# A decoder kernel's offset layer: adding the two value products of a pair on POOL ahead of the identity sum on PE

### What does this kernel compute?

```python
OFFSETS = sorted(set(range(33)) | {48, 64, 96, 128, 192})      # 38 offsets
q, k, v = split(x @ qkv_w.T + qkv_b)                            # 16 heads of 8
for i, o in enumerate(OFFSETS):
    qk = einsum('bhnd,bhnd->bhn', q, shift(k, o))
    lg = qk * inv * (1.0 + qs[..., i]) + pos_bias[i]
p = softmax(stack(logits), axis=-1)                             # over the 38 offsets
out = 0
for i, o in enumerate(OFFSETS):
    out = out + p[..., i][..., None] * shift(v, o)              # the part that changes
out = out * if_gain
out = out_flat * sigmoid(x @ gate_w.T + gate_b) @ out_w.T + out_b
```

### What does the change do?

In `o_values` POOL adds the second block of a pair to the first, in place, once DVE has written them; PE then waits for POOL in place of DVE, and adds one block per pair in place of two. A new signal, `pv_added`, stands between POOL and PE. DVE's product and its wait for a free product buffer (`pv_used`) stay as they were. Four spans of this layer in the planner's table change; the spans of the other stages hold the same values as before and are only moved in the file.

```diff
-        ("stats", "o"): 6.05, ("norm", "o"): 1.51, ("turn_norm", "o"): 2.27, ("o_project", "o"): 1.88,
-        ("o_scores", "o"): 1.73, ("o_turn", "o"): 0.52, ("o_max", "o"): 1.2, ("o_norm", "o"): 2.02,
+        ("stats", "o"): 6.05, ("norm", "o"): 1.63, ("turn_norm", "o"): 2.2, ("o_project", "o"): 1.88,
+        ("o_scores", "o"): 1.73, ("o_turn", "o"): 0.45, ("o_max", "o"): 1.2, ("o_norm", "o"): 2.32,
...
+        pv_added = signal("pv_added", [(b, k, half) for _, b, k in during("o_values") for half in range(2) if (k, half) in OPAIRS])
...
-                    pe.wait_ge(pv_ready.s, pv_ready.at(b, k - 1, half))
-                    for u in range(2):
-                        mm = pe.matmul(banks_t[:, acc, 0:SEQ], ident, value_prod(lane, k - 1, half)[:, u, :],
-                                       start=(k == 1 and half == 0 and u == 0), stop=((k - 1, half) == OPAIRS[-1] and u == 1))
-                    mm.then_inc(pv_used.s, 1)
+                    pe.wait_ge(pv_added.s, pv_added.at(b, k - 1, half))
+                    pe.matmul(banks_t[:, acc, 0:SEQ], ident, value_prod(lane, k - 1, half)[:, 0, :],
+                              start=(k == 1 and half == 0), stop=(k - 1, half) == OPAIRS[-1]).then_inc(pv_used.s, 1)
...
-            emit = {"stats": inverse_root, "chunk": second_half}
+            def add_pairs(s, b, k):
+                lane = stream_of(s, b)
+                for half in range(2):
+                    if (k, half) in OPAIRS:
+                        after(pv_ready, b, k, half)
+                        pair = value_prod(lane, k, half)
+                        pool.tensor_tensor(pair[:, 0, :], pair[:, 0, :], pair[:, 1, :], ALU.add).then_inc(pv_added.s, 1)
+
+            emit = {"stats": inverse_root, "o_values": add_pairs, "chunk": second_half}
```

More of the change, by code:

```diff
@@ L185 @@
 ENDS = {(f, e): step for f in EXPERTS for _, e, _, _, _, last, step in PIECES[f] if last}
[L189 to L194, removed]
+SPAN = {
+        "stats": 5.5, "norm": 1.3, "turn_norm": 1.2, "project": 2.2, "split": 9, "begin": 0, "max": 1.3,
+        "split_max": 1.5, "turn_max": 4, "core": 1.3, "back": 2.6, "turn": 1.4, "out": 2, "cross_project": 2.5,
+        "cross_khat": 2.5, "cross_scores": 2.8, "cross_turn": 2.5, "cross_out": 3, "logits": 1.2, "chunk": 1.5,
+        "select": 2, "o_project": 2.5, "o_scores": 2.9, "o_turn": 0.9, "o_max": 1.6, "o_norm": 1.8, "o_back": 0.9,
+        "o_values": 1.4, "o_out": 3,
[2 rows of a table added]
         ("stats", "a0"): 2.2, ("norm", "a0"): 0.16, ("turn_norm", "a0"): 1.2, ("project", "a0"): 2.92,
```

### Where does the old version spend its time?

How to read it: one execution, slowest core, us unless ns; L and a number is a source line. 1 busy time by engine, 2 the same in 40 slices (tenths; PEclk the granted TensorE clock), 3 DMA queues, 4 the chain that set the end, 5 groups by cost and what they waited for, 6 DMA issues and landing times.

```text
span 4171.4 us, 77110 instructions
## 1 busy us (share of the span) xinstructions
PE 3472.2 (83%) x27060; PEld 2580.5 (62%) x27060; DVE 2871.5 (69%) x8713; ACT 1567.4 (38%) x3422; POOL 836.3 (20%) x2836
## 2 busy tenths in 40 slices
PE   3666678888788789999999999976799998897667
PEld 1333467767444678888666666654688886454346
DVE  4776478888678456666888888856444445886566
ACT  1555554554355224444211111124433333453443
POOL 2111256676111220000001000011100000111123
PEclk8998579999899679999999999988899999998889
DMA  3111000000221000000010000011000001211110
GB/s 115 45 43 26 1 1 12 1 1 11 79 52 44 1 1 9 1 1 1 1 43 1 1 1 1 8 31 44 15 1 1 1 1 32 51 48 38 44 39 20
DMA packets 163957, 90.56 MB, mean 22 GB/s; under 512 B 48662, under 2 KB 160278, under 8 KB 162934
## 3 DMA queue, kind: packets, MB, share of 16 engines
q1 hardware_dynamic: 162570, 70.97, 6.9%
q10 hardware_dynamic: 1008, 14.65, 0.9%
HBM read 27.97 MB, written 2.30 MB: 7 GB/s over the span
## 4 chain that ended last, share of the span: by engine, by line
PE 49%; DVE 26%; issue 7%; POOL 6%; ACT 6%; SPq 4%; DMA 2%; DVEq 0%; ACTq 0%; POOLq 0%
PE banks L967 10%; PE banks L948 8%; PE banks L950 8%; SPq L1918 3%; DVE negm L1439 3%; PE banks L1064 3%; ACT work L1094 2%; PE banks L849 2%; POOL work L1841 2%; DVE negm L1436 2%; ACT work L1131 2%; PE banks L1052 2%; PE banks L825 1%; DVE k_stack L1788 1%; PE banks L662 1%
## 5 line engine op out<-in xcount | busy, mean ns | idle before, releaser
L967 PEld LDWEIGHTS banks<-weights,work 128*128 128x128 f32 (+1 forms) x4096 | 599.0, 196 | 109.8 <-DVE work L1664 36.8
L967 PE MATMUL banks<-weights,work 128*128 128x128 f32 (+1 forms) x4096 | 630.9, 284 | 28.3 <-ACT work L1200 21.9
L948 PE MATMUL banks<-xnT,weights 128*128 128x256 f32 x1984 | 616.0, 395 | 24.8 <-ACT work L1200 21.1
L1826 POOL TENSOR_SCALAR rstd<-var 128x2 int32<-128x2 int32 (+1 forms) x192 | 38.0, 198 | 2967.3 <-DVE var L1336 2965.2
L1131 ACT ACTIVATE work<-banks 128x384 f32<-128x384 f32 (+1 forms) x896 | 426.1, 536 | 371.0 <-PE banks L754 120.6
L950 PE MATMUL banks<-xnT,weights 128*128 128x256 f32 x1856 | 563.6, 386 | 0.0
L1094 ACT ACTIVATE work<-banks 128x512 f32<-128x512 f32 (+3 forms) x432 | 219.5, 515 | 634.7 <-PE banks L1019 412.7
L950 PEld LDWEIGHTS banks<-xnT,weights 128*128 128x128 f32 x1856 | 360.7, 194 | 51.3
L948 PEld LDWEIGHTS banks<-xnT,weights 128*128 128x128 f32 x1984 | 321.1, 196 | 49.1 <-ACT work L1200 24.2
L1685 DVE SCALAR_TENSOR_TENSOR x<-banks,gates,x 128x128 f32<-128x128 f32 x960 | 287.9, 344 | 57.9 <-PE banks L967 46.3
L1841 POOL TENSOR_SCALAR work<-work 128x256 f32<-128x256 f32 x256 | 293.0, 1144 | 141.7 <-ACT work L1198 128.4
(11 more groups left out here) (256 smaller groups left out, 6510.0 us busy)
## 6 DMA issues: line engine op xcount, KB each, us to landing
q_stack<-work SPq DMA_DIRECT2D x480, 64.0 KB, 2.0
k_stack<-work SPq DMA_DIRECT2D x288, 64.0 KB, 2.0
q_stack<-in_rows_q SPq DMA_DIRECT2D x100, 64.0 KB, 2.2
weights<-in_packed ACTq DMA_DIRECT2D x1, 4226.0 KB, 13.7
weights<-in_packed ACTq DMA_DIRECT2D x1, 3932.0 KB, 14.2
weights<-in_packed ACTq DMA_DIRECT2D x1, 3168.5 KB, 13.5
k_stack<-work SPq DMA_DIRECT2D x192, 16.0 KB, 1.8
q_stack<-negmT SPq DMA_DIRECT2D x160, 12.0 KB
```

What stands on the lines that cost most here:

```text
L948: mm = pe.matmul(ps[:, 0:SEQ], w(f"{f}_w1")[:, c * P:(c + 1) * P], xnT[:, lane, :], start=True, stop=True)
L967: mm = pe.matmul(banks_t[:, acc, t * P:(t + 1) * P], hid[p0:p1, lane, chunk % 3, t * P:(t + 1) * P], w(f"{f}_w2")[p0:p1, chunk * P:(chunk ...
```

### How long did it take before?

| | before |
|---|---|
| median of 3 runs | 4171.1 us (4167.09 to 4178.86) |
| the profiled execution's own time | 4173.23 us |
| span of the profiled execution | 4171.4 us |
| PE busy over the span | 3472.2 us (83%) |
| DVE busy over the span | 2871.5 us (69%) |
| ACT busy over the span | 1567.4 us (38%) |
| POOL busy over the span | 836.3 us (20%) |
| granted TensorE clock, mean | 0.918 |
| identity sums of this layer (L1064), first to last start | 2047.8 to 2764.6 us |

### What did the forecast say?

The prediction took PE as the offset layer's first limit, with DVE 11% behind. From 4171 us it took 45 us for halved identity sums and added 12 us for waits and interference: 4138 us, range 4095 to 4185 us.

### Did it help?

The edit cost 1.0% of the run time.

| | before | after |
|---|---|---|
| median | 4169.1 us (4 runs, 4164.66 to 4178.86) | 4215.57 us (4 runs, 4199.82 to 4224.99) |
| the profiled execution's own time | 4173.23 us | 4224.99 us |
| its span | 4171.4 us | 4223.2 us |
| PE busy | 3472.2 us | 3413.3 us |
| POOL busy | 836.3 us | 1068.2 us |

The kernel became slower: the ratio is 1.0104, 95% interval 1.0069 to 1.014, which is 29 to 58 us. The forecast was 4138 us, with 4095 to 4185 us as its range.

The account below looks back on a forecast made before the run.

Parts of the forecast that it names:

- PE is the first limit of the layer, DVE stands 11% behind: Offset layer: PE busy 194.8 of 200 us at the full clock, DVE 172.1, so PE limits first.
- Halving the identity sums gives back half of their share of the chain of waits, 45 us: PE's identity sums in the offset layer: half of their 12.6% of the chain, 6.3% of about 720 us, saves 45 us.
- The floor that the prediction took from DVE's busy share: Offset layer: 720 us times 172/200 is 619 us, leaving some 100 us of room for the saving.
- The moved spans count as nothing: Four spans of the offset layer in the planner's table: their move was counted as nothing.
- One addition takes about 1 us, within 0.2 and 1.14: Each of 304 POOL additions of 128x256: about 1 us, some 300 us of POOL work in 720, no limit by volume.
- 10 to 15 us for waits and mutual hindrance: Offset layer: PE waiting when DVE is late or POOL is inside a root, plus DVE-POOL interference; 12 us in the sum.
- PE's clock stays at its full level: Offset layer: PE's busy time was read at the full clock; the sum has no term for a lower one.
- The strongest way to the slower side: DVE-to-PE loop, 160 steps: a 1.1 us addition each, 170 us half hidden, giving 4210 us; slower by over 0.3%: chance 0.19.

### Why was the prediction wrong?

The forecast was 4171 us, less 45 us for half of the identity sums on PE, plus 12 us for waits and for the meeting of DVE and POOL: 4138 us. The measured 4215.6 us are 46 us to the other side. The table puts the kernels in a row, each with more of the change than the one above. The kernels of the third and fourth row leave the second offset of each pair out of the sum, and serve for their time alone. The fifth row differs from the fourth in two things, PE's waits and the order of the root, so its 17 us are the sum of both. The root is the inverse root of a unit's variance, 13 small operations on POOL; the new spans are the four changed numbers in the planner's table. Time is the median; layer is the time from the first to the last value copy (the DVE instruction that copies a unit's values into the padded buffer) in the trace.

| kernel | time, us | ratio to before (95%) | layer, us |
|---|---|---|---|
| before | 4169.1 | | 678.4 |
| + new spans | 4151.9 | 0.9959 (0.9944 to 0.9974) | 666.9 |
| + PE adds one block per pair | 4129.8 | 0.9904 (0.9887 to 0.992) | 647.0 |
| + POOL's additions, with nothing of PE's waiting for them | 4150.0 | 0.996 (0.9946 to 0.9974) | 659.6 |
| + PE waits for them; inverse root in four parts | 4167.0 | 0.9996 (0.9983 to 1.0009) | 678.2 |
| + inverse root in one piece (the change) | 4215.6 | 1.0104 (1.0069 to 1.014) | 716.5 |

**The main cause.** POOL works its instructions in order, and the change put the additions that PE waits for into the same order as the inverse root of each unit's variance, which holds POOL for 5.3 us. Once per unit, PE idles 4.5 us at an identity sum (13 of 16 units; 3.3 to 3.9 us in two of the last), then DVE idles 3.5 to 4.3 us for want of PE's next results. Cutting the root into four parts between the additions, with all the work kept, brought the kernel from 4215.6 to 4167.0 us; leaving its twelve Newton operations out brought it to 4171.6 us. So 44 to 49 us, each good to some 15 us, hang on this one place in POOL's order, 38 us of them by the length of the layer, and without it the change would have been no slower than before. In the layer 25 us of the 38 are waits of PE for POOL (116.4 us in the change, 91.0 us with the root in parts), and up to 15 us are PE's matmuls at a lower clock. All this is with the new spans: with the old ones put back alone, root in one piece, the kernel took 4181.6 us and the wait was 2.9 us.

Point by point:

- *PE is the first limit of the layer, DVE stands 11% behind.* Right as a reading, but the second limit was too near for the saving to be worth much.
- *Halving the identity sums gives back half of their share of the chain of waits, 45 us.* This step failed in size. With PE's saving alone, on the new spans, the kernel fell from 4151.9 to 4129.8 us: 22 us. A share of the chain says what a line holds now, not what takes its place: PE's waits for DVE's products at these sums rose to 61.7 us (0.2 us with the new spans alone), DVE was busy 184 of 200 us, and the granted clock fell from 1.00 to 0.97. The floor that the prediction took from DVE's busy share, 619 us of 720, was not reached: with PE's saving alone the same stretch, first to last identity sum, lasted 675 us.
- *The moved spans count as nothing.* Wrong. Alone they make the kernel 17 us faster (4151.9 us); with the additions in place they make it 34 us slower (4181.6 us with the old spans). With the old spans the wait at the root is 2.9 us, with the new ones 4.5 us.
- *One addition takes about 1 us, within 0.2 and 1.14.* Within the bounds, and shorter: 0.73 us in the median, 0.79 to 0.81 us in the mean. POOL's 237.7 us of additions are no limit by volume. The Trainium skill, GPSIMD Engine Reference, section 3.1, gives 4497 ns for an f32 `tensor_tensor` add of 2048 elements, 2.2 ns each; an estimate from it, by length alone, is 0.56 us for 256 elements. The trace has 0.73 us, 0.17 us more.
- *10 to 15 us for waits and mutual hindrance.* This is the step that turned the sign. In its place the runs show three terms: 20 us with the additions off PE's path, where POOL and DVE meet; 17 us more when PE waits for them (mostly 0.4 to 1.3 us at a time) with the root in parts; and 49 us for the root in one piece. By the length of the layer they are 12.6, 18.6 and 38.3 us. The prediction named the root, but counted only its busy time, 4 us per unit, where it holds POOL for 5.3 us from its first operation to its last. It priced the wait as 1 us or more somewhere, not as 4.5 us of PE, then DVE's idle time, in nearly every unit.
- *PE's clock stays at its full level.* The prediction took this for granted. PE's idle time of 4.47 us is followed by a stretch at a lower granted clock, 0.67 over 5 us in one unit and 0.50 in the next. Added up over the layer's groups, PE's matmuls are busy 700.3 us in the change and 685.3 us with the root in parts, so the clock holds at most some 15 of the 44 to 49 us.
- *The strongest way to the slower side: one addition of 1.1 us in the loop of each of 160 steps, 4210 us.* The time came out near that by luck, the reason is mostly another one: additions in ordinary steps cost 17 us; a single collision per unit costs 49.

What stays open: why the new spans cost 34 us with the additions in (4181.6 us with the old ones, 4215.6 us with the new), beyond the longer wait at the root; how the missing half of PE's saving splits between DVE and the clock; and how the 20 us of POOL's additions off the path split. DVE's score products took 15 us longer, and POOL's root also delays the copy that waits for it, but no run took one of them away alone.

### What carries over to other kernels?

Before work is moved to an idle engine, list what else that engine has in its order and for how long it holds it. Its busy share (20% here) says nothing of that: one 5 us block per 46 us, ahead of a result on which PE waits, cost twice what the halved identity sums saved (49 and 22 us). If the move is still wanted, break the long block up between the short ones. And when a line's share of the chain is used to price a saving, look how near the second engine is: with DVE 86% busy, the saving came out at half of its share.

### What did the runs show of the hardware?

- A DVE instruction with two inputs from SBUF holds up POOL, and is held up by it. POOL's first two operations of a root, on two columns, take 1.09 and 1.05 us beside DVE's score products, and 0.19 to 0.20 us otherwise; a pair of additions takes 2.39 us beside the score products and 2.02 us beside another such DVE instruction (the subtraction of the maximum from the logits), and 1.41 us otherwise. A root that meets no such instruction lasts 3.5 us in place of 5.3. In the other direction the longest score product of 128x1024 was 1.23 us without the additions and 1.74 us with them. DVE's value products, with one input from PSUM and one from SBUF, stayed at 0.68 us. By the Trainium skill, GPSIMD Engine Reference, section 8, POOL contends with DVE instructions that have two SBUF inputs; the trace agrees.
- The granted clock can fall after quite short idle times of PE, but need not. It was 0.67 in the 5 us behind a wait of 4.47 us, and 0.71 in the 5 us around one of 2.10 us in the kernel with the root in parts, where four records of the identity sum took 1.85 us in place of 1.39. With the additions off PE's path PE waited 2.1 us twice per unit, and the clock was 1.00 from 2200 to 2600 us.
- The spans of a planner and the placement of work interact: the same four numbers gave -17 us with one division of work and +34 us with the other.
